# The first chunk's convolutions of each next group of segments, issued one unit behind each of the first inverse transforms of the group that ends

**Profiler page.** How to read it: one execution, slowest core, us unless ns; L and a number is a source line. 1 busy time by engine, 2 the same in 40 slices (tenths; PEclk the granted TensorE clock), 3 DMA queues, 4 the chain that set the end, 5 groups by cost and what they waited for, 6 DMA issues and landing times.

```text
span 2699.3 us, 79140 instructions
## 1 busy us (share of the span) xinstructions
PE 2404.0 (89%) x34045; PEld 1839.4 (68%) x34045; DVE 1713.6 (63%) x2320; ACT 1451.2 (54%) x1834; POOL 490.5 (18%) x503
## 2 busy tenths in 40 slices
PE   3598899768995799699999999999899998999998
PEld 1477788645664444288888888888577776677676
DVE  6666566776888435466666676762667673674673
ACT  1133333566776215466666666662666663664663
POOL 3354455112330059300000000001000001000000
PEclk8699999999998899799999999999899999999999
DMA  6011111045000249845555455447799995665452
GB/s 212 29 51 35 51 45 41 26 148 138 4 3 1 79 173 360 252 112 138 125 124 137 119 131 136 114 96 183 107 123 131 130 127 133 118 124 115 58 58 44
DMA packets 209514, 292.38 MB, mean 108 GB/s; under 512 B 65077, under 2 KB 128919, under 8 KB 205783
## 3 DMA queue, kind: packets, MB, share of 16 engines
q1 hardware_dynamic: 193879, 222.60, 39.5%
q0 software_dynamic: 15424, 66.60, 7.6%
HBM read 225.12 MB, written 116.08 MB: 126 GB/s over the span
## 4 chain that ended last, share of the span: by engine, by line
PE 53%; DMA 3%; DVE 1%; ACT 1%; SPq 0%; issue 0%; POOL 0%; DVEq 0%; POOLq 0%
PE psZ L1700 38%; PE psC L1680 11%; PE psZ L1724 3%; DMA F<-filt_rows 2%; DVE Y L1821 1%; DMA xo<-spill 1%; PE psT L1713 1%; ACT Y L1777 1%; DMA area<-ufreq 0%; SPq L1583 0%; SPq L1584 0%; ACT zT L1794 0%; ACT area L1786 0%; SPq L1591 0%; POOL out_x L1653 0%
## 5 line engine op out<-in xcount | busy, mean ns | idle before, releaser
L1821 DVE SCALAR_TENSOR_TENSOR Y<-psC,scales,Y 128x1024 f16<-128x1024 f32 x768 | 976.7, 1283 | 437.1 <-ACT Y L1777 436.6
L1700 PE MATMUL psZ<-Y,M 128*128 128x256 f16 x9216 | 1175.4, 276 | 0.9 <-issue 0.9
L1777 ACT ACTIVATE Y<-psC,scales 128x1024 f16<-128x1024 f32 (+2 forms) x864 | 878.5, 1020 | 493.0 <-PE psC L1680 461.9
L1700 PEld LDWEIGHTS psZ<-Y,M 128*128 128x128 f16 x9216 | 858.7, 96 | 179.5 <-issue 1.4
L1680 PE MATMUL psC<-F,area 96*128 96x256 f16 (+3 forms) x6144 | 394.1, 221 | 52.7 <-DVE Y L1821 33.4
L1680 PEld LDWEIGHTS psC<-F,area 96*128 96x128 f16 (+3 forms) x6144 | 247.3, 96 | 177.8 <-issue 76.3
L686 ACT ACTIVATE win<-psX 100x1024 f32<-100x1024 f32 x128 | 130.9, 1023 | 220.7 <-PE psX L626 220.7
L793 DVE COPY wide<-psW 100x1024 f32<-100x1024 f32 x128 | 152.4, 1220 | 42.8 <-PE psW L614 41.5
L626 PE MATMUL psX<-weights,strip 128*100 128x128 f32 x1024 | 140.3, 281 | 23.7 <-issue 13.5
L626 PEld LDWEIGHTS psX<-weights,strip 128*100 128x100 f32 x1024 | 112.7, 133 | 31.0 <-issue 13.8
L1627 POOL DMA_DIRECT2D M<-mats x16 | 11.5, 720 | 652.4 <-PE psZ L1700 625.7
(11 more groups left out here) (219 smaller groups left out, 2295.9 us busy)
## 6 DMA issues: line engine op xcount, KB each, us to landing
area<-ufreq SPq DMA_DIRECT2D x72, 768.0 KB
ufreq<-shared SPq DMA_DIRECT2D x48, 512.0 KB, 5.3
area<-ufreq SPq DMA_DIRECT2D x48, 512.0 KB
ufreq<-ufreq POOLq DMA_DIRECT2D x42, 512.0 KB, 5.4
filt_rows<-filt SPq DMA_DIRECT2D x12, 1152.0 KB
F<-filt_rows SPq DMA_DIRECT2D x48, 288.0 KB
area<-ufreq SPq DMA_DIRECT2D x96, 128.0 KB
ufreq<-ufreq POOLq DMA_DIRECT2D x42, 256.0 KB, 6.0
```

The source lines that it names most:

```text
L1700: last = nc.tensor.matmul(psZ[:, s, 0:COLS], M[:, mh, kq], bass.AP(Y, first, [[8 * YP, P], [across, 2], [XS, 2], [2, XS // 2]]), start=(kq ...
L1777: nc.scalar.activation(dst, src, ACT.Copy, scale=scales[:, 0:1]).then_inc(y_hi, 1)
L1821: nc.vector.scalar_tensor_tensor(out=low, in0=src, scalar=scales[:, 0:1], in1=high, op0=ALU.mult, op1=ALU.subtract).then_inc(y_lo, 1)
```

**Timings so far.**

| what | value |
|---|---|
| median time | 2701.25 us |
| the profiled execution: time, span | 2701.1 us, 2699.3 us |
| PE, DVE, ACT busy | 89%, 63%, 54% |
| mean granted TensorE clock | 0.958 |
| VectorE, one low half of a unit (L1821), mean | 1283 ns |
| ScalarE, one high half of a unit (L1777), whole units | 1.11 us |
| ScalarE, one copy of a transposed item (L1794) | 0.49 us |
| VectorE, one add of an item (L1839), mean | 426 ns |
| TensorE, start of one item's inverse to the next, groups 0 to 2 | 1.62 us |
| end of the inverse transforms of group 0, 1, 2 | about 1892.7, 2288.3, 2489.3 us |

**Computes.**

```python
def _compute_spectral(u, sigma, phi, Mpp, Mpm):
    U_plus, U_minus = _stu_conv(phi, u, PADDED_SL)      # FFT convolution with 16 filters
    s = sigma ** SIGMA_POW
    out = jnp.einsum('btkd,k,kde->bte', U_plus, s, Mpp)
    return out + jnp.einsum('btkd,k,kde->bte', U_minus, s, Mpm)
...
for i, frac in enumerate((1, 2, 4, 8)):
    xi = x[:, :T // frac]
    si = _stu(xi, sigma, phi, M_u[i], M_phi_plus[i], M_phi_minus[i])
    outs.append(jnp.pad(si, ((0, 0), (0, T - si.shape[1]), (0, 0))))
...
return jnp.sum(jnp.stack(outs, axis=-1) * weights, axis=-1)
```

**Patch.** The convolutions of chunk 0 of group n + 1 leave the head of that group's work. One unit of them is issued on TensorE behind each of the first 8 inverse transforms of group n, and ScalarE's and VectorE's passes over these units are issued behind their work for the same items. ScalarE also copies item 0 ahead of the loop, and then item x + 1 ahead of the unit x. Loads and waits are as they were.

```diff
+                    for u in range(UNITS):
+                        conv(groups[0], 0, 0, u)
                     for g in groups:
-                        for u in range(UNITS):
-                            conv(g, 0, 0, u)
                         for u in range(UNITS):
                             conv(g, 0, 1, u)
...
                                 transposes(g, x + 1)
                             inverse(g, x)
 
+                            if g.n < 3 and x < UNITS:
+                                conv(groups[g.n + 1], 0, 0, x)
+
...
+                    for u in range(UNITS):
+                        filtered_out(groups[0], 0, 0, u)
                     for g in groups:
-                        for s in range(2):
-                            for u in range(UNITS):
-                                filtered_out(g, 0, s, u)
+                        for u in range(UNITS):
+                            filtered_out(g, 0, 1, u)
...
+                        transposed_out(g.item)
                         for x in range(g.items):
-                            transposed_out(g.item + x)
+                            if x + 1 < g.items:
+                                transposed_out(g.item + x + 1)
+                            if g.n < 3 and x < UNITS:
+                                filtered_out(groups[g.n + 1], 0, 0, x)
...
                             v = xo[:, t % 4, po::2]
                             nc.vector.tensor_tensor(v, psZ[:, y % 2, 0:SEG], v, ALU.add).then_inc(o_added, 1)
+                            if g.n < 3 and x < UNITS:
+                                filtered_out(groups[g.n + 1], 0, 0, x)
```

**Outcome.** The kernel now needs 0.61% less time.

The kernel takes 2684.28 us with the change (median of 7 runs, 2676.18 to 2690.45) against 2701.25 us before (median of 7 runs, 2695.41 to 2705.12). The ratio is 0.9939 with a 95% interval of 0.9922 to 0.9956: faster by 16.5 us, between 12 and 21. The profiled execution's span is 2682.5 us.

A forecast was written before the change was run, and what follows sets the result against it. TensorE was taken as the bound, except at group changes, where ScalarE and VectorE pace the first chunk with two psC buffers. The terms -10.8 - 9.2 + 2.2 = -17.8 us gave 2683.5 us, range 2678 to 2692.

The forecast's parts named there:

- Group 0 to 1, said to gain 10.8 us: First convolution to the next mixdown's second part: 17.4 us before, 6.6 us forecast, a gain of 10.8.
- TensorE stays the bound of an item: In an item with a unit, ScalarE's 0.49 + 1.11 and VectorE's 0.43 + 1.28 us stay under TensorE's 1.62 + 0.40.
- 3.4 us are left behind the last item: Group 0 to 1: the second chunk's first unit is still convolved and filtered before the second part, about 3.4 us.
- TensorE's price of a unit: Each convolution put behind an inverse transform costs TensorE 0.40 us; eight cost 3.2 us.
- Group 2 to 3, said to gain 9.2 us: 17.25 us before, 8.0 us forecast: 2.5 drain, 1.5 first part, 3.2 convolutions, 0.8 second chunk's; a gain of 9.2.
- that term of the sum: Group 2 to 3: the first mixdown part takes 1.5 us, its clock kept up by a busy TensorE.
- Group 1 to 2, said to lose 2.2 us: Transposes and slot 1's load move up to 3.2 us later; the first part from 2302.5 to about 2304.7 us.
- The way to a slower kernel: Fixed engine orders make each of 24 items a 4.3 us serial chain: about 2737 us; chance of slower 0.04.
- The low end of the range: 2678 us, if added convolutions partly fall into TensorE's idle and an earlier load removes small waits in group 1.
- The clock as the whole cause: Filler-run rival: a busy TensorE's clock is most of the gain; passages fall 5 us or more each, time 10 or more.

**Why the prediction was right.**

The prediction was 2683.5 us, a gain of 17.8 us, and 2684.28 us were measured, a gain of 16.5 (12 to 21). The stage works through four groups of segments; each is convolved and mixed down in chunks of eight units, and then its items are transformed back. The main cause of the gain: at the changes from group 0 to 1 and 2 to 3 the eight units of the new group's first chunk used to pass alone through two `psC` buffers, ScalarE and VectorE. From group 0 to 1 that took 14.2 us, in which TensorE waited 9.0 us for VectorE. The change puts the units behind the old group's inverse transforms, where ScalarE and VectorE have idle time. From the last write-out of the old group to the second mixdown part of the new one, 0 to 1 fell from 70.85 to 60.66 us and 2 to 3 from 31.60 to 23.65 us. Interleaved alone they took 11.9 us (7.6 to 16.5) and 7.8 us (4.3 to 11.3) off the time.

**Group 0 to 1, said to gain 10.8 us: 10.2 measured.** The mechanism was right: TensorE stays the bound of an item, and 3.4 us are left behind the last item, as said. The term that was too small is TensorE's price of a unit. I took its own 0.40 us, but an item with a unit went from 1.62 to 2.10 us, 0.48 more. Eight times 0.08 us is the missing 0.6.

**Group 2 to 3, said to gain 9.2 us: 8.0 measured.** The same 0.6 us is missing. The rest is the clock: I said that a busy TensorE would keep it up and that the first part would take 1.5 us. In the profile of the full change that part took 2.09 us and the next 2.28. With only this change of group interleaved they took 1.53 us each behind exactly the same waits, and the passage was 22.89 us: 0.8 us are the clock's. With the full change and the earlier load of the second slot they took 2.74 us each, and the passage was 24.50. The clock went either way for the same work, so that term of the sum held in one trace of three.

**Group 1 to 2, said to lose 2.2 us: 2.5 measured.** This was the counterweight, and it was right in kind and in size. Group 2's second slot may be loaded only when group 1's transposes are done, as their input lies there. The added convolutions delayed the last transposes, the load left 3.7 us later after the old group's last write-out (I had said 3.2), took the same 14.7 us, and TensorE waited 12.16 us for it. About 0.9 us of the delay was won back, as the first part came 0.96 us behind the load's landing and not 1.85. With this change of group interleaved alone the passage was 52.84 us instead of 50.66; with the load released after 11 of the 16 transposes it left 7.1 us earlier and the passage fell to 46.92. That shows the load's issue as the cause. The size, 2.5 us, is less sure: other traces with the old order had 49.89 to 51.91 us here, and one, in which an unrelated transfer came 4.6 us sooner, 42.81.

**The way to a slower kernel, a serial chain of 4.3 us in each item, did not happen.** Each item took 2.10 us, and ScalarE and VectorE idled 0.61 and 0.49 us in it. Transposing one item ahead, and copying it ahead of the unit's pass on ScalarE, should be what keeps the inverse transform of the next item fed; no run leaves this out.

**The low end of the range counted on load waits in group 1 going away.** They did not: in the profiled executions they were 2.7 us before and 5.8 us after, and between 1.5 and 4.4 us in the six other kernels, with no order that follows the change. Group 1's length scatters too (342.4 to 346.7 us). The runs do not show why.

**The clock as the whole cause is ruled out.** In the kernel before, filler matmuls kept the granted clock at 1.00 through the first chunk's phases, without moving a unit, and the passages 0 to 1 and 2 to 3 fell by 2.0 and 1.8 us, not by 10.2 and 8.0.

The Trainium skill, "TensorE: Matmul & The Clock Gate", section "Step-by-step: what each phase is for", says that matmuls stay in program order and that only weight loads are pulled ahead. The traces agree: with the change TensorE stood 12.16 us before the second chunk's first convolution, waiting for its load.

**What to carry to other kernels.**

Where a pipeline refills at a seam and one engine stands waiting for the others, look for a neighbouring stage in which those others idle, and issue the refill's units one by one there; the cost is the bound engine's own work (0.48 us a unit here), and the gain is the length of the refill less that cost and less what is left behind the stage (17.4 - 3.8 - 3.4 = 10.2 us here). Before doing so, ask at each seam what the refill was already hidden under: where a load's issue ends the wait, moving the work ahead of that issue loses (here 2.5 us), and releasing the load by the exact data it overwrites is what gains (6.3 us of passage here), up to what its own queue still has to issue first. When runs of one kernel spread over 10 us, single seams are to be measured between fixed points of the program in the trace and not by the total.

**What the hardware showed that was not expected.**

The transposes put on TensorE as filler did not hold its clock. With three of them behind each first-chunk unit, TensorE was busy for 12.31 of 14 us and the granted clock of the stretch was 0.54, about the lower level of 1.2 GHz; with four f32 matmuls in their place it was busy for 11.89 of 13 us at 1.00, 2.4 GHz. The Trainium skill, "TensorE: Matmul & The Clock Gate", section "Part 4: PE-mode transpose", says that transposes don't count as a busy TensorE in the same way and don't bring the full clock. By that rule the first filler had to fail. The two traces agree with it but do not isolate it: the transposes filled 0.55 us behind a unit at full clock and the matmuls 1.16, and in the first phase TensorE still waited 3.3 us for VectorE with the transposes (1.4 us at once before the clock fell) and 1.1 with the matmuls.

The clock also differed for the same work: behind the same waits of 0.79 and 1.33 us the two first parts of group 3 took 2.09 and 2.28 us in one kernel, 1.53 and 1.53 us in a second and 2.74 and 2.74 in a third, whose programs are the same in this stretch. From the first of these waits to the end of the second part the granted clock was 0.75, 1.00 and 0.58.
